# Feed-forward's column chains in two halves, moved beside attention and beside feed-forward

## The chip, the cores and the metric

The kernel runs on one core of a Trainium2 chip. The metric is device time in microseconds, the median of several executions. The core's engines work side by side, each through its own instructions in order, and wait for one another on semaphores: TensorE (PE, matmuls and transposes; its weight loads are PEld), VectorE (DVE), ScalarE (ACT), GpSimd (POOL) and SyncE (SP), which issues the DMAs here.

## The reference, cut to what matters

A stack of four layers runs on x of 4 x 512 tokens with 256 features. Only the first, a hyperbolic transformer block, is touched. After attention it computes, for every token (a row), with `c` columns of one number per token:

```python
a = expmap0(logmap0(attn) @ w_o + b_o)       # output product
x = mobius_add(x, expmap0(gate_a * logmap0(a)))      # first residual
u = expmap0(layer_norm(logmap0(x)) * scale + shift)
h = expmap0(logmap0(u) @ w_f1 + b_f1)
f = expmap0(logmap0(h) @ w_f2 + b_f2)
x = mobius_add(x, expmap0(gate_f * logmap0(f)))      # second residual
out = x + input
```

`expmap0`, `logmap0` and `mobius_add` scale a row by functions (tanh, arctanh, inverse square root, quotients) of its norm and of dot products. In the kernel a norm and the factors are columns, and the rows are scaled by them.

## The kernel before, in words

Tokens are 16 tiles of 128 (4 batches of 4 tiles; a tile is 128 partitions x 256 features). Factors stand in `C`, [128, 24, 16]: 24 kinds of column, one entry per tile. A *link* is one small VectorE instruction on such columns; each waits for the one before (`link`, L65). Where a step needs an inverse square root, VectorE signals (`ask`, L71), ScalarE answers with Ln and Exp (`rsqrt`, L106), and VectorE refines the answer with three links (`newton`, L81). A tanh needs another table set of ScalarE than exp and ln: one table load before it and one after (L1018, L1019).

`project_to_heads`, `attend` and `feed_forward` are three blocks, one after the other. A block ends when all engines have ended it.

`attend` walks 64 groups, 16 for each batch. In every group TensorE makes scores for the next group (L557), does work of the batch before (`between`) and multiplies the probabilities with v (L570); ScalarE takes two exponentials of 1024 columns (L673); VectorE copies and divides. The finishing of batch i - 1 (turning, normalizing, output product, gain, dot products) stands between the groups of batch i. The last batch is finished after the loop, alone: attention's tail.

`feed_forward` begins with the chains of the first residual for all 16 tiles at once (`mobius(0, ...)`, L1086 to L1105): scaling of all tiles on ScalarE (L1024), `move` (L1111) and statistics (L1120) on VectorE, the layer norm's chain (`norm_columns`, L137), centring and modulation (L1127, L1132), squares on ScalarE (L991), the clamp. SyncE loads the weights at the start of the block (L927, into `ff_out`'s memory); ScalarE rounds them to fp32r (L1029) and GpSimd subtracts for the low parts (L1194). TensorE waits for both low parts before anything else.

Then come four batches. In each, ScalarE scales the four tiles (L1041), TensorE turns them, ScalarE copies the high and VectorE the low part (L1044, L1143). TensorE makes the hidden rows of tiles 0 to 3 (L964), VectorE adds the bias (L1148), TensorE turns a tile's hidden rows (L954), ScalarE copies them high (L1051), VectorE low (L1159), TensorE multiplies (L975), VectorE copies out (L1153). ScalarE also squares the hidden rows (L991). The tiles go through in steps, one tile each: turn j + 1, multiply j.

After the fourth batch the chains of the second residual run for all tiles: clamp, bias (L1172), squares, gain (L1077), squares and dot products (L1082), tanh, scaling (L1024), move, adding the input (L1180). TensorE turns the result tile by tile (L941), two banks of PSUM, and ScalarE copies it out (L1000). The next block is the second layer, a recurrent one.

The order on every engine is the order in which the code is written; no planner is involved.

Of the kernel before, what the change touches and what calls it, by code (L numbers as in the profile page):

```python
# [2 lines left out]

# [4 lines left out]
ALU = mybir.AluOpType  # L8
# [8 lines left out]
P = 128  # L17
# [43 lines left out]
def vector_columns(dve, step, ready, done, at):  # L61

    count = {"step": 0, "ready": 0, "done": 0}
# [33 lines left out]
def scalar_columns(act, step, ready, done, at):  # L97

    count = {"step": 0, "ready": 0}
# [36 lines left out]

def norm_columns(dve, columns, c, BS, MV, meanwhile=None):  # L137

    link, ask, answered, newton, _clamp, _count = columns
    mean, var = MV[:, 0, :], MV[:, 1, :]  # L140

    link(dve.tensor_tensor(mean, BS[:, :, 1], BS[:, :, 4], ALU.add))
    link(dve.tensor_scalar(mean, mean, 0.5, None, ALU.mult))
    link(dve.tensor_tensor(c(16), BS[:, :, 1], BS[:, :, 4], ALU.subtract))
    link(dve.tensor_tensor(c(16), c(16), c(16), ALU.mult))
    link(dve.tensor_tensor(var, BS[:, :, 2], BS[:, :, 5], ALU.add))
    link(dve.tensor_scalar(var, var, 1.0 / D, None, ALU.mult))
    link(dve.scalar_tensor_tensor(var, c(16), 0.25, var, ALU.mult, ALU.add))
    link(dve.tensor_tensor(c(21), mean, mean, ALU.mult))
    link(dve.tensor_tensor(c(21), c(21), var, ALU.add))  # L150
    link(dve.tensor_scalar(c(22), c(21), float(D), None, ALU.mult))
    ask(dve.tensor_scalar(c(0), c(22), EPS2, None, ALU.max))
    if meanwhile:
        meanwhile(0)
    newton(c(1), c(0), c(16))
    link(dve.tensor_tensor(c(2), c(0), c(1), ALU.mult))
    ask(dve.tensor_scalar(c(2), c(2), MAX_TANH, None, ALU.min))

    link(dve.tensor_tensor(c(16), c(2), c(2), ALU.mult))
    link(dve.tensor_scalar(c(17), c(16), 1.0 / 15, None, ALU.mult))  # L160
    for odd in (13, 11, 9, 7, 5, 3):
        link(dve.scalar_tensor_tensor(c(17), c(17), 1.0 / odd, c(16), ALU.add, ALU.mult))
    link(dve.scalar_tensor_tensor(c(17), c(17), 1.0, c(2), ALU.add, ALU.mult))
    link(dve.tensor_scalar(c(18), c(2), 0.25, None, ALU.is_lt))
    answered()
    link(dve.tensor_tensor(c(3), c(3), c(4), ALU.subtract))
    link(dve.scalar_tensor_tensor(c(17), c(3), -0.5, c(17), ALU.mult, ALU.add))
    link(dve.tensor_tensor(c(17), c(17), c(18), ALU.mult))
    link(dve.scalar_tensor_tensor(c(17), c(3), 0.5, c(17), ALU.mult, ALU.add))
    link(dve.tensor_tensor(c(17), c(17), c(1), ALU.mult))  # L170

    link(dve.tensor_tensor(c(16), c(17), c(17), ALU.mult))
    link(dve.tensor_tensor(c(16), c(16), var, ALU.mult))
    ask(dve.tensor_scalar(c(5), c(16), 1e-6, None, ALU.add))
    if meanwhile:
        meanwhile(1)
    newton(c(6), c(5), c(16))
    link(dve.tensor_tensor(c(18), c(17), c(6), ALU.mult))
# [258 lines left out]
def attend(nc, w_o, b_o, ada, X, QKV, HF, C, XU, ident, squared):  # L437
# [5 lines left out]
    with ExitStack() as ctx:  # L443
# [3 lines left out]
        def sem(name):  # L447
            return ctx.enter_context(nc.semaphore(name))
# [10 lines left out]
        OT = sb("o_t", [P, 4, S])  # L459
        SSH = sb("o_ss", [P, NT, H])  # L460
# [61 lines left out]
        with nc.Block() as block:  # L522
# [124 lines left out]
            def c(n):  # L647
                return C[:, n, 0:NT]
# [5 lines left out]
            def _(act):  # L654
# [12 lines left out]
                for g in range(G):  # L667
# [1628 lines left out]
```

## Time and profile before

| | us |
|---|---|
| median of 3 runs | 2257.31 (2255.86 to 2257.5) |
| the profiled execution | 2259.86 |
| its span, first to last instruction | 2258.1 |
| PE, PEld busy | 2053.8, 1654.1 |
| DVE, ACT, POOL busy | 1572.1, 833.3, 9.3 |
| mean granted TensorE clock | 0.72 |

The page gives shares over the whole span. The stages differ much, so windows of the trace say more: they give the busy time of each engine between two points of the span. The timeline gives the instructions in order, with the idle time of the engine ahead of one in brackets and who ended it. In the timeline "x4" groups four instructions alike, and its time is from the first start to the last end.

### The profile page before, as it was taken

To read this page: it belongs to the slowest core of one execution; us is meant where nothing else is said; L and a number is where in the kernel's file an instruction comes from. 1 tells how busy PE (TensorE), PEld (TensorE's weight loads), DVE (VectorE), ACT (ScalarE), POOL (GpSimd) and SP (SyncE) were. 2 spreads that over 40 slices of the span, in tenths; PEclk is the share of its full clock that TensorE was granted. 3 is DMA by queue.
4 is the path that set the end of the run, shared out by engine and by line. 5 is a ranking of instruction groups with operands and counts; after the bars stand their busy time and mean duration, and the time that the engine had idled before them with its cause. 6 is when DMAs were issued, how large, how long until landed. Compare 5 with 4: busy or idle time off the path is not lost. (4 is left out here: it accounts for less than half of the span.)

```text
span 2258.1 us, 77535 instructions
## 1 busy us (share of the span) xinstructions
PE 2053.8 (91%) x31937; PEld 1654.1 (73%) x31937; DVE 1572.1 (70%) x8502; ACT 833.3 (37%) x2939; POOL 9.3 (0%) x6
## 2 busy tenths in 40 slices
PE   6799924952999999999999999999899999999998
PEld 3423313851899999999999999999777777678887
DVE  5756476456788888888888888887565555665665
ACT  2386743444222222222222222222221221265664
POOL 0000010000000000000000000000000000000000
PEclk9899966985555555555555555555599999999999
DMA  2000010001000000000000000000100000021320
GB/s 101 8 1 1 1 49 1 1 0 52 8 13 13 8 13 13 13 9 13 13 13 8 13 13 8 9 4 4 40 1 1 0 1 1 1 66 47 107 80 38
DMA packets 25594, 44.57 MB, mean 20 GB/s; under 512 B 4244, under 2 KB 17172, under 8 KB 24984
## 3 DMA queue, kind: packets, MB, share of 16 engines
q1 hardware_dynamic: 25240, 39.62, 5.4%
q8 instruction: 250, 4.10, 0.7%
q14 instruction: 104, 0.85, 0.1%
HBM read 37.52 MB, written 2.10 MB: 18 GB/s over the span
## 5 line engine op out<-in xcount | busy, mean ns | idle before, releaser
L1351 PE MATMUL gate_sums<-reset_parts,u_parts 128*128 128x4 f16 x6144 | 280.2, 170 | 2.8 <-DVE reset_parts L1533 0.9
L1351 PE MATMUL gate_sums<-fresh_parts,u_parts 128*128 128x4 f16 x6144 | 279.6, 169 | 1.8 <-DVE fresh_parts L1547 0.4
L1351 PEld LDWEIGHTS gate_sums<-fresh_parts,u_parts 128*128 128x128 f16 x6144 | 236.7, 106 | 53.5 <-DVE fresh_parts L1547 1.3
L1331 PE MATMUL gate_sums<-x_parts,w_x_parts 128*128 128x64 bf16 x2304 | 267.6, 230 | 0.0
L1351 PEld LDWEIGHTS gate_sums<-reset_parts,u_parts 128*128 128x128 f16 x6144 | 237.8, 107 | 29.7 <-DVE reset_parts L1533 4.6
L1408 ACT ACTIVATE r_gate<-gate_sums 128x8 f32<-128x8 f32 x512 | 91.0, 178 | 442.6 <-PE gate_sums L1351 442.6
L1351 PE MATMUL gate_sums<-state_parts,u_parts 128*128 128x4 f16 x6144 | 252.5, 168 | 0.0
L1351 PE MATMUL gate_sums<-kept_parts,u_parts 128*128 128x4 f16 x6144 | 245.2, 168 | 0.0
L1351 PEld LDWEIGHTS gate_sums<-state_parts,u_parts 128*128 128x128 f16 x6144 | 220.7, 105 | 0.0
L1351 PEld LDWEIGHTS gate_sums<-kept_parts,u_parts 128*128 128x128 f16 x6144 | 202.9, 105 | 14.9
L1413 ACT ACTIVATE candidate<-gate_sums 128x8 f32<-128x8 f32 x512 | 91.0, 178 | 218.0 <-PE gate_sums L1351 218.0
L1331 PEld LDWEIGHTS gate_sums<-x_parts,w_x_parts 128*128 128x128 bf16 x2304 | 156.3, 115 | 0.0
L1737 ACT ACTIVATE activated<-ps 128x512 f32<-128x512 f32 x96 | 57.4, 598 | 257.2 <-PE ps L1670 257.2
L673 ACT ACTIVATE probs<-ps_attn 128x1024 f32<-128x1024 f32 x128 | 124.0, 1021 | 42.6 <-PE ps_attn L557 40.9
L2199 DVE TENSOR_TENSOR hidden_low<-activated,hidden_high 128x512 fp32r<-128x512 f32 x96 | 66.1, 690 | 103.4 <-ACT activated L2068 103.1
L1547 DVE TENSOR_TENSOR fresh_parts<-z_scaled,candidate 128x8 f16<-128x8 f32 x512 | 85.3, 167 | 75.8 <-ACT candidate L1413 12.0
L1533 DVE TENSOR_TENSOR reset_parts<-r_gate,states 128x8 f16<-128x8 f32 x512 | 85.5, 167 | 64.9 <-ACT r_gate L1408 58.7
L1692 PE MATMUL ps<-hidden_part,l_more_weights_high 128*128 128x512 f32 x384 | 123.9, 404 | 1.3 <-DVE hidden_part L1850 1.3
L1410 ACT ACTIVATE z_gate<-gate_sums 128x8 f32<-128x8 f32 x512 | 91.0, 178 | 90.1 <-PE gate_sums L1351 90.0
L1541 DVE TENSOR_SCALAR z_scaled<-z_gate,scales 128x8 f32<-128x8 f32 x512 | 115.1, 225 | 0.0
L1536 DVE TENSOR_TENSOR reset_parts<-reset_state,reset_parts 128x8 f16<-128x8 f32 x512 | 85.8, 168 | 17.8
L1550 DVE TENSOR_TENSOR fresh_parts<-fresh,fresh_parts 128x8 f16<-128x8 f32 x512 | 85.2, 166 | 18.0
(444 smaller groups left out, 3994.0 us busy)
## 6 DMA issues: line engine op xcount, KB each, us to landing
e_weights_raw<-in_l SPq DMA_DIRECT2D x16, 1024.0 KB, 7.5
next_weights<-in_l SPq DMA_DIRECT2D x28, 256.0 KB, 2.7
x_tokens<-in_x SPq DMA_DIRECT2D x1, 2048.0 KB, 12.1
ff_out<-in_l SPq DMA_DIRECT2D x2, 1024.0 KB, 6.3
next_raw<-in_l SPq DMA_DIRECT2D x2, 1024.0 KB, 7.2
out_t<-xt SPq DMA_DIRECT2D x2, 1024.0 KB, 3.9
w_ada_sb<-in_l SPq DMA_DIRECT2D x1, 1536.0 KB, 6.6
w_qkv_sb<-in_l SPq DMA_DIRECT2D x1, 768.0 KB, 13.5
```

The lines of the kernel that those rows point to most:

```text
L673: act.activation(PR[:, m % 4, :, :], PS[:, 2 * (m % 3):2 * (m % 3) + 2, :], ACT.Exp, scale=1.0 / math.sqrt(HD)).then_inc(probs_ready, 1)
L1331: pe.matmul(gate(half, g)[:, :, m, :], Wx[:, wp, k, w], XP[:, half, xp, k, :].rearrange("p (t b) -> p t b", b=B), start=False, stop=False, ...
L1351: mm = pe.matmul(out[:, m, :], U[:, u, k, w], parts[:, part, k, :], start=False, stop=last, skip_group_check=True)
L1408: act.activation(R[:], gate(half, 1)[:, t, :, :], ACT.Sigmoid, scale=1.0 / SUMS).then_inc(r_ready, 1)
L1410: act.activation(Z[:], gate(half, 0)[:, t, :, :], ACT.Sigmoid, scale=1.0 / SUMS)
L1413: act.activation(CAND[:], gate(half, 2)[:, t, :, :], ACT.Tanh, scale=1.0 / SUMS).then_inc(n_ready, 1)
L1533: dve.tensor_tensor(RP[:, 0, :, :], R[:], old, ALU.mult).then_inc(ra_ready, 1)
L1536: dve.tensor_tensor(RP[:, 1, :, :], RH[:], RP[:, 0, :, :], ALU.subtract).then_inc(rb_ready, 1)
L1541: dve.tensor_scalar(ZS[:], Z[:], factor_h, None, ALU.mult).then_inc(zs_ready, 1)
L1547: dve.tensor_tensor(ZP[:, 0, :, :], ZS[:], CAND[:], ALU.mult).then_inc(za_ready, 1)
L1550: dve.tensor_tensor(ZP[:, 1, :, :], ZN[:], ZP[:, 0, :, :], ALU.subtract).then_inc(zb_ready, 1)
L1692: mm = pe.matmul(PS[:, OUT + f, :], w[wp][:, e, m, f * P:f * P + P], HP[hp][:, u % 3, :], start=(u == 0 and wp + hp == 0), stop=(u == NU - ...
```

## The change: what it does

- The chains of the first residual are cut in two halves, tiles 0 to 7 (`FirstVector`, `FirstScalar` with 0, HALF) and 8 to 15 (`rest`). The first half runs in `attend`: its pieces stand after the other work of groups 0 to 14 of the last batch and within the tail. The second half runs in `feed_forward` beside batches 0 and 1.
- The second residual's chains for tiles 0 to 7 run beside batches 2 and 3, those for tiles 8 to 15 after the last batch. Each piece stands between two steps (`beside(i, n)` on VectorE; a list in the loop on ScalarE).
- SyncE loads both weights in `attend`, once the tangents of batch 1 are turned, into the dead memory of QKV, which now lives on through feed-forward and also holds x1, the hidden rows and the output.
- GpSimd has no part: VectorE subtracts for the low parts. ScalarE copies W1 after the first batch's clamped tiles and W2 after its transposed copies. TensorE waits for each low part only where it is used.
- ScalarE, no longer VectorE, copies the products out, after the step's high part.
- At the end TensorE turns into four banks, and the copies of tiles 0 to 7 stand among ScalarE's work for the second half.
- `attend` and `feed_forward` allocate their semaphores under `cleanup_on_exit`, as `project_to_heads` does, which clears them behind a barrier of all engines.

The code of the pieces is that of before (`norm_columns` and `mobius` cut into functions), on 8 columns instead of 16. The diff, cut to its core:

```diff
 def attend(...)  # sync
+                sp.wait_ge(attn_turned, 2 * NT)
+                for n, w in enumerate((w_f1, w_f2)):
+                    raw = QKV[:]...
+                    sp.dma_start(raw, w.rearrange("(k p) n -> p k n", p=P)).then_inc(ff_in[n], 16)
 # attend, scalar, in the loop over groups (i batch, n group)
+                    if i == LAST and n == 0:
+                        half.length()
+                    if i == LAST and n == 2:
+                        half.gained()
+                    if i == LAST and n == 4:
+                        half.tangent()
+                    if i == LAST and 7 <= n < 11:
+                        half.scale(2 * n - 14)
+                        half.scale(2 * n - 13)
+                    if i == LAST and n == 13:
+                        half.norm()
+                    if i == LAST and n == 14:
+                        half.logs()
+                half.spread()
                 for j in range(NT):
                     square_o(B - 1, j)
                 rsqrt(HR[:], SSH[:], LT[:])
+                for t in range(4):
+                    half.square(t)
                 rsqrt(c(1), c(0), c(20))
+                for t in range(4, HALF):
+                    half.square(t)
+                half.clamp()
 # attend, vector, in the loop and behind it
+                    if i == LAST and n == 0:
+                        dve.wait_ge(dotted, 2 * HALF)
+                        half.ask_length()
+                    if i == LAST and n == 2:
+                        half.ask_gained()
+                    if i == LAST and n == 4:
+                        half.ask_tangent()
+                    if i == LAST and n == 6:
+                        half.ask_scale()
+                    if i == LAST and 8 <= n < 12:
+                        for t in (2 * n - 16, 2 * n - 15):
+                            half.move(t)
+                        for t in (2 * n - 16, 2 * n - 15):
+                            half.stats(t)
+                    if i == LAST and n == 12:
+                        half.ask_norm()
+                    if i == LAST and n == 14:
+                        half.ask_logs()
+                        half.series()
                 copy_o(G // 4 - 1)
+                half.ask_spread()
...
                 ask_heads(i)
+                half.factor()
+                for t in range(4):
+                    half.centre(t)
+                for t in range(4):
+                    half.modulate(t)
                 ask_rows()
+                for t in range(4, HALF):
+                    half.centre(t)
+                for t in range(4, HALF):
+                    half.modulate(t)
                 tangents(i)
+                half.ask_clamp()
+                half.clamp()
 # feed_forward, scalar: a batch
                 for i in range(B):
+                    if i % 2 == 0:
+                        act.wait_ge(residual.u_clamped, i // 2 + 1)
                     for j in range(NT):
+                        act.activation(US[:, j, :], U[:, i * NT + j, :], ACT.Copy, ...)
+                    if i == 0:
+                        act.wait_ge(ff_in[0], 16)
+                        act.activation(W1[0][:], F1, ACT.Copy).then_inc(w_high, 1)
...
                     for j in range(NT):
                         t = i * NT + j
                         square_hidden(t)
                         act.wait_ge(h_turned, t + 1)
                         if j >= 2:
                             act.wait_ge(ff_mm, t - 1)
                         act.activation(HTR[0][:, j % 2, :], PS[:, 4:6, :]..., ACT.Copy).then_inc(h_high, 1)
+                        if j:
+                            copy_out(t - 1)
+                        if (i, j) == (0, 0):
+                            rest.gained()
+                        elif (i, j) == (0, 1):
+                            rest.tangent()
+                        elif (i, j) == (0, 2):
+                            for n in range(HALF, W):
+                                rest.scale(n)
...
+                        elif i == 2 and j < 2:
+                            for n in range(4 * j, 4 * j + 4):
+                                square_out(n)
...
+                        elif (i, j) == (2, 3):
+                            for n in range(HALF):
+                                square_gained(n)
+                        elif (i, j) == (3, 0):
+                            tangent(0, HALF)
+                        elif (i, j) == (3, 1):
+                            arrive()
+                            for n in range(HALF):
+                                scale(n)
+                    copy_out(i * NT + NT - 1)
 # feed_forward, vector: a batch
                     for j in range(NT - 1):
                         add_bias(j)
+                        beside(i, j)
+                    low_hidden(0)
                     add_bias(NT - 1)
+                    beside(i, 3)
+                    for j in range(1, NT):
+                        low_hidden(j)
+                        beside(i, j + 3)
-            @block.gpsimd
-            def _(pool):
-                for n, (w, (high, low)) in enumerate(((F1, W1), (F2, W2))):
-                    pool.wait_ge(w_high, n + 1)
-                    pool.tensor_tensor(low[:], w, high[:].bitcast(F32), ALU.subtract).then_inc(w_low, 1)
```

`beside(i, n)`, by batch and place: batch 0: length, W2's low part, gained, tangent, scale, four moves and four statistics, the same again and the norm's first chain. Batch 1: logs, series, nothing, spread, factor with four centrings and modulations, four more of each, clamp. Batch 2: clamp's request, clamp and two bias adds, two, four, length, its clamp and eight gains, eight dot products. Batch 3: gained, tangent, nothing, scale, four moves, four moves, eight input adds.

## Rows read from the trace of the kernel before

**Rows 1.** Windows: stretch, length, busy us of PE, PEld, DVE, ACT, POOL, clock, DMA, GB/s.

```profile
240.00:292.00 52.00, 48.44 (x348) 16.14 (x344) 27.29 (x102) 36.80 (x44) 0.00 (x0) 1.00 0.00 1
292.00:315.30 23.30, 9.31 (x40) 7.69 (x40) 16.00 (x63) 4.14 (x13) 0.00 (x0) 0.77 0.00 0
315.30:368.80 53.50, 0.00 (x0) 0.00 (x0) 44.56 (x135) 24.76 (x67) 9.14 (x2) 0.50 0.15 52
368.80:484.30 115.50, 111.23 (x736) 100.94 (x736) 52.80 (x80) 45.35 (x80) 0.00 (x0) 0.97 0.00 1
484.30:537.20 52.90, 10.39 (x32) 4.62 (x32) 36.28 (x127) 36.46 (x105) 0.00 (x0) 0.54 0.00 0
225.50:228.90 3.40, 3.00 (x16) 0.75 (x16) 2.65 (x11) 1.83 (x3) 0.00 (x0) 0.55 0.00 0
```

**Rows 2.** Timeline: start us, us, engine, line, instruction xcount [idle before <-releaser].

```profile
291.31 0.69 DVE L729 COPY o_t<-ps_attn 128x512 f32<-128x512 f32 x1
...
315.29 1.28 ACT L985 ACT_TABLE_LOAD   x1 [10.85 <-PEq L522]
...
333.43 9.28 DVE L1111 SCALAR_TENSOR_TENSOR x<-x_tokens,cols,xt 128x256 f32<-128x256 f32 x4
...
368.79 1.70 ACT L1041 ACTIVATE u_clamped<-xt,cols 128x256 f32<-128x256 f32 x4 [1.00 <-DVEq L1136]
...
369.44 1.09 PE L941 MATMUL ps_ff<-ident,u_clamped 128*128 128x128 f32 x4 [60.05 <-ACT u_clamped L1041]
...
535.89 1.27 ACT L1000 ACTIVATE xt<-ps_ff 128x256 f32<-128x256 f32 x2 [0.18 <-PE ps_ff L941]
...
537.87 0.38 SPq L1296 DMA_DIRECT2D u_h_sb<-in_l  x1
```

**Rows 3.** Timeline of the chain stretches, one row for each price.

```profile
319.30 1.28 ACT L1018 ACT_TABLE_LOAD   x1
...
320.83 1.28 ACT L1019 ACT_TABLE_LOAD   x1
...
326.34 1.40 DVE L1120 BATCH_NORM_STATS2 bn_ff<-x 128x6 f32<-128x256 f32 x4
...
327.66 1.66 DVE L1111 SCALAR_TENSOR_TENSOR x<-x_tokens,cols,xt 128x256 f32<-128x256 f32 x4
...
330.53 3.69 ACT L1029 ACTIVATE w_f_high<-ff_out 128x2048 fp32r<-128x2048 f32 x2
...
348.43 1.22 DVE L162 SCALAR_TENSOR_TENSOR cols<-cols 128x16 f32<-128x16 f32 x6
...
487.31 0.42 ACT L991 ACTIVATE junk_act_ff<-ff_out 128x256 f32<-128x256 f32 x1
...
487.91 0.42 ACT L991 ACTIVATE junk_act_ff<-ff_out 128x256 f32<-128x256 f32 x1
```

**Rows 4.** Timeline of attention batch 2, a wait of ScalarE.

```profile
218.39 1.94 ACT L673 ACTIVATE probs<-ps_attn 128x1024 f32<-128x1024 f32 x2 [0.28 <-PE ps_attn L557]
...
221.04 1.94 ACT L673 ACTIVATE probs<-ps_attn 128x1024 f32<-128x1024 f32 x2 [0.72 <-PE ps_attn L557]
...
225.07 0.20 ACT L110 ACTIVATE cols<-cols 128x4 f32<-128x4 f32 x1 [2.09 <-DVE cols L755]
...
225.90 1.94 PE L570 MATMUL ps_attn<-probs,v_ones 128*32 128x512 f32 x8 [2.24 <-DVE o_t L729]
...
229.67 1.94 ACT L673 ACTIVATE probs<-ps_attn 128x1024 f32<-128x1024 f32 x2 [2.34 <-PE ps_attn L557]
```

**Rows 5.** Timeline of one step of a feed-forward batch.

```profile
388.08 1.23 DVE L1159 TENSOR_TENSOR hidden_t_low<-ps_ff,hidden_t_high 128x1024 fp32r<-128x1024 f32 x1 [0.64 <-ACT hidden_t_high L1051]
...
389.69 1.04 PE L954 MATMUL ps_ff<-ident,hidden 128*128 128x128 f32 x8
...
390.76 1.02 ACT L1051 ACTIVATE hidden_t_high<-ps_ff 128x1024 fp32r<-128x1024 f32 x1 [1.69 <-PE ps_ff L954]
...
391.82 1.23 DVE L1159 TENSOR_TENSOR hidden_t_low<-ps_ff,hidden_t_high 128x1024 fp32r<-128x1024 f32 x1 [1.50 <-ACT hidden_t_high L1051]
```

More of the change, by code:

```diff
@@ L134, in head_factors, with norm_parts @@
                                   sums[:, 1, :].unsqueeze(2).broadcast_to([P, n, H]), ALU.mult, ALU.min))
-def norm_columns(dve, columns, c, BS, MV, meanwhile=None):
+def norm_parts(dve, columns, c, BS, MV):
     link, ask, answered, newton, _clamp, _count = columns
     mean, var = MV[:, 0, :], MV[:, 1, :]
[L142 to L178, printed above, removed]
@@ new lines, with __init__, length, gained @@
+class FirstScalar:
+    def __init__(self, act, r, columns, a, z):
+        self.act, self.r, self.tiles = act, r, range(a, z)
+        self.arrive, self.rsqrt, _count = columns
+        self.c = lambda n: r.C[:, n, a:z]
+    def length(self):
+        self.rsqrt(self.c(10), self.c(9), self.c(20))
+    def gained(self):
+        self.rsqrt(self.c(13), self.c(12), self.c(20))
+    def tangent(self):
+        self.arrive()
+        self.act.activation(self.c(15), self.c(14), ACT.Tanh).then_inc(self.r.cols_done, 1)
+        self.act.preload_act_table_set("natural_log_exp_and_others")
+    def scale(self, t):
+        r = self.r
+        if t == self.tiles[0]:
+            self.arrive()
+        self.act.activation(r.XU[:, t, :], r.XU[:, t, :], ACT.Copy, scale=r.C[:, 5, t:t + 1]).then_inc(r.scaled, 1)
+    def norm(self):
+        self.rsqrt(self.c(1), self.c(0), self.c(20))
+    def logs(self):
+        self.arrive()
+        self.act.activation(self.c(3), self.c(2), ACT.Ln, scale=1.0, bias=1.0)
+        self.act.activation(self.c(4), self.c(2), ACT.Ln, scale=-1.0, bias=1.0).then_inc(self.r.cols_done, 1)
+    def spread(self):
+        self.rsqrt(self.c(6), self.c(5), self.c(20))
+    def square(self, t):
+        r = self.r
+        self.act.wait_ge(r.u_ready, t + 1)
+        if t:
+            self.act.wait_ge(r.u_squared, t)
+        self.act.activation(r.junk[:], r.XU[:, t, :], ACT.Square, accum_out=r.C[:, 7, t:t + 1]).then_inc(r.u_squared, 1)
+    def clamp(self):
+        self.rsqrt(self.c(8), self.c(7), self.c(20))
@@ L985, in _ @@
                 act.preload_act_table_set("natural_log_exp_and_others")
-                arrive, rsqrt, count = scalar_columns(act, act_step, cols_ready, cols_done, at)
-                def squares(i, j, rows, column, before):
-                    act.wait_ge(squared, i * NT + j + before + 1)
-                    act.activation(JKA[:, 0:rows.shape[-1]], rows, ACT.Square,
-                                   accum_out=C[:, column, bass.ds(i * NT + j, 1)]).then_inc(squared, 1)
-                def tiles(src, i, j):
-                    return src[:, bass.ds(i * NT + j, 1), :].rearrange("p a d -> p (a d)")
@@ new lines, in _, with square_hidden, copy_out @@
+                arrive, rsqrt, count = columns
+                rest = FirstScalar(act, residual, columns, HALF, W)
+                def square_hidden(t):
+                    act.wait_ge(h_out, 2 * (t + 1))
+                    if t:
+                        act.wait_ge(h_squared, t)
+                    act.activation(JKH[:], HB[:, t % NT, :], ACT.Square, accum_out=C[:, 7, t:t + 1]).then_inc(h_squared, 1)
+                def copy_out(t):
+                    act.wait_ge(ff_mm, t + 1)
+                    act.activation(FO[:, t, :], bank(t % NT, 0, D), ACT.Copy).then_inc(ff_copied, 1)
@@ L1134, in _, with c, ask_out @@
-                dve.wait_ge(squared, 2 * W + 1)
-                clamp(c(7), c(8), c(19), c(16))
-                dve.sem_inc(u_clamp, 1)
-                dve.wait_ge(loads, 64)
-                for i in range(B):
+                rest = FirstVector(dve, residual, columns, HALF, W)
+                def c(n, a, z):
+                    return C[:, n, a:z]
+                def ask_out(a, z):
+                    dve.wait_ge(h_squared, z)
+                    ask(dve.tensor_scalar(c(7, a, z), c(7, a, z), EPS2, None, ALU.max))
```

619 lines of the change are left out of this document (426 added, 193 removed).

## The prediction

> **What bounds the kernel now.** I read the windows first. From 240 to 292 us (the last attention batch) TensorE is busy 48.4 of 52.0 us at full clock. From 315.3 to 368.8 it does nothing: VectorE is busy 44.6 of 53.5 us and ScalarE 24.8. From 368.8 to 484.3 TensorE is busy 111.2 of 115.5, VectorE only 52.8 and ScalarE 45.4. From 484.3 to 537.2 TensorE does 10.4 us of transposes [rows 1]. So there are two holes, 53.5 and 52.9 us, in which chains of small column instructions run alone, and beside the matmuls two engines are half idle. The timeline gives the edges: the block's table load starts at 315.3, the first clamped tile at 368.8, TensorE after an idle 60.05 us at 369.4, the last transposed copies end at 537.2 and the next block issues its first load at 537.9 [rows 2]. What follows (1720 us to the end of the span) is not touched.
>
> **Prices.** A chain link costs 0.21 us (six in 1.22 and the step to the next). Four moves take 1.66, 1.6 where the next group overlaps, and four statistics 1.32 from start to start; I count gains, centrings, modulations and bias adds, of the moves' kind and shape, at 0.40 each. A squared tile on ScalarE costs 0.60 from start to start. A tanh with its two table loads costs 1.28 + 0.25 + 1.28 = 2.8. Two 2048-column weight copies on ScalarE take 3.69, 1.85 each [rows 3]. VectorE's 2048-column difference isn't in the trace: by the 1.23 for 1024 columns [rows 5] it is at least 1.2, and at most the 9.28 of rows 2; I take 2.3, twice the 1024-column row less one start-up, as it is nearest.
>
> **Step 1, the first hole goes: -52.1.** The column work of tiles 0 to 7 moves into attention, that of 8 to 15 into the first two feed-forward batches. The weight loads move into attention batch 2, where SyncE's queue holds nothing else, and they are wanted some 100 us later, so they cost nothing; without that lead ScalarE would wait for them ahead of its first transposed copy. What is left of 53.5 us is one table load, 1.4 us. Among what goes are four moves that took 9.28 us instead of 1.66 while GpSimd ran [rows 2].
>
> **Step 2, the last attention batch grows: +12.4.** ScalarE has 15.2 us free here [rows 1], and gets 8.1 us of work; VectorE 24.7 free and 17.7 of work. By busy time both fit, and 0 is the lower end. But both run in order, and ScalarE is one group ahead of VectorE, so whenever ScalarE waits for a chain link issued in the same group the next exponentials wait too. Such a wait is in the trace: before 225.07 ScalarE waited 2.09 us, TensorE then 2.24, and two groups took 229.67 - 221.04 = 8.6 us [rows 4] where two as long as the one before (2.65) would be 5.3: 3.3 lost. Walking group by group: in group 0 VectorE makes the length's link only behind a copy and a divide that wait for TensorE's transposes, so ScalarE's two instructions end 2.8 us after the next pair of exponentials was due. TensorE's slack takes some back, and the pair after it is 1.7 late (+1.7); in group 2 an 8-link chain (1.65) stands behind a divide and a sum, +4.9; group 4's tanh and table loads (2.8) go straight into ScalarE's time, +7.1 with the slack used up; eight scalings (3.2) in groups 7 to 10 fall where ScalarE is back to back, +10.1; 0.9 is regained; groups 13 and 14 wait for the 11-link and the 5-link chain, +12.2. VectorE's last copy, at 291.3 now [rows 2], comes at 303.7. Upper end: five waits at 3.3 plus 2.8, about 20.
>
> **Step 3, attention's tail grows: +7.8.** Twelve links (2.5), sixteen half-modulating instructions (6.3) and a clamp (about 1.3) enter a 23.3 us stretch whose VectorE is busy 16.0 [rows 1]. The last copies of attention wait about 0.9 for the clamp in ScalarE's queue. 2.5 + 6.3 + 1.3 - 3.2 + 0.9 = 7.8, the 3.2 being the waits filled with what overlaps there. Bounds 3 and 10.
>
> **Step 4, feed-forward grows: +30.4.** Its start: ScalarE copies W1 (1.85) ahead of the transposed copies and VectorE subtracts (2.3) ahead of its own, so the first matmul starts 7.1 instead of 3.4 us after the first clamped tile: +3.8. The boundaries: copy_out now sits on ScalarE behind TensorE's last product, and the next clamped tiles stand behind it; now they are made under the products. Copy 0.4, four tiles 1.7, minus overlap: +2 at each of three, and 1.0 more where the clamp chain of tiles 8 to 15 is awaited. The steps: now a step takes 391.82 - 388.08 = 3.74 us, all of it TensorE's; the transposes start at 389.69, the high part at 390.76, the low part ends at 393.05, and TensorE wants it at 389.69 + 3.74 = 393.43, only 0.4 later [rows 5]. In the new order ScalarE waits for the products (2.9), copies out (0.45), does a piece of column work, squares (1.25), copies high (1.05), and VectorE takes low (1.25): that is 4.05 against 3.8 with no piece, so nearly every microsecond of a piece is late by itself. An example, batch 2, second step: products of tile 0 end at 433.1; copy out to 433.6, four squares to 436.0, hidden square to 437.25, high to 438.3, low to 439.6, where TensorE had finished tile 1 at 437.4: 2.2 late. The large ones are: batch 0 tanh 2.8 and eight scalings 3.3; batch 1 four and four squares with VectorE's 4.0 of factor, centre and modulate; batch 2 squares 2.4, 2.4 and 4.8; batch 3 tanh 2.8 and scalings 3.3. Walked step by step the batches take 42.4 (with the start), 33.6, 35.1 and 34.7 us, 145.8 where 115.5 is now. Lower end 8 (only start and boundaries), upper 40.
>
> **Step 5, the last hole shrinks: -22.6.** Eight tiles instead of sixteen remain: clamp 1.8, bias adds 3.3, squares 4.8 behind four transposed copies (2.6) put first, length 0.9, gains 3.2, squares 4.8 partly behind four more copies, then tanh and scale chain 5.3, scalings, moves and the last eight copies 8.4. Summed with overlaps 30.3 against 52.9. Bounds 27 and 35.
>
> **Step 6, the clock: +9; barriers: +1.** After the 2.24 us gap [rows 4] TensorE ran from 225.5 to 228.9 at a granted clock of 0.55 [rows 1], nearly all of it at the lower level, 1.2 GHz. My walk has gaps of 1.7 to 4 us: three in attention, one or two per feed-forward batch and three boundaries. Twice the time for work of 3.4 us is 1.7 lost. Counting half of the gaps at 1.6 each, where nothing else is later, 2.7 + 5.6, and 0.8 for a later rise at the start; bounds 0 and 20. Freeing semaphores in two more blocks with a barrier: I take 1 (bounds -0.5 and 2; the nearest rows are the two at the next block's edge, 537.2 to 537.9 [rows 2]).
>
> The profiled execution took 2259.86 with a span of 2258.09; the median shown is 2257.31. -52.1 + 12.4 + 7.8 + 30.4 - 22.6 = -24.1; + 9.1 + 1 = -14.0. Span 2244, median 2243.
>
> **The skill against this.** The pair of table loads shows 1.28 us each, the second right behind the tanh [rows 3]. The Trainium skill (ScalarE: Activation LUTs, "What ACT_TABLE_LOAD costs") adds a drain of about 1380 ns to each switch. This trace doesn't show it. By that rule each of the three tanhs beside TensorE costs 2.76 us more by its figure, an estimate from that page: 2251. And the Trainium skill (TensorE: Matmul & The Clock Gate, "HAM oscillation — how this bites in real kernels") warns that waits between bursts of matmuls let the clock fall each time; the trace agrees in kind with the one fall cited.
>
> **Rivals.** (a) The chains hide. The busy shares speak for it: VectorE and ScalarE have over 60 us each free beside feed-forward [rows 1]. Then attention costs 0, the tail 7.8, feed-forward 8 and the rest 1: 2257 - 52 - 23 + 17 = 2199. Against it: the 0.4 us of slack [rows 5] and the wait priced in rows 4. (b) Slower: the clock stays low through feed-forward. Its 111.2 us of TensorE at 0.97 [rows 1] are 216 at half clock, where I count 152 for the stage: 2243 + 64 = 2307. It decides once TensorE spends 28 us more than I count at half clock, since each costs 0.5. Against it: dense stretches of 8 us per batch remain, and after the fall at 225.5 the clock reads 1.00 from 240 on [rows 1]. (c) No change: the growth of steps 2 to 4 is 65 us, not 50.6, because the waits of steps not walked singly add up: 2257. For it: each wait in rows 4 cost more than its own length; against it: the walk counts both queues already. (d) Each table load holds ScalarE for as long again, 1.28 more, six loads beside TensorE's work: 2243 + 7.7 = 2251. Against it: the second load starts 1.53 after the first, which leaves 0.25 for the tanh and nothing for a pause [rows 3].
>
> **How the numbers follow.** Forecast 0.61, (a) 0.12, (b) 0.10, (c) 0.14, (d) 0.03. The likeliest gives the time, 2243. Below 0.2% (4.5 us) this kernel's measurement can't tell a change from none. Faster: 0.58 of the forecast, (a), (d) and 0.02 of (c), 0.75. Same: 0.03 of the forecast and 0.09 of (c), 0.12. Slower: (b) and 0.03 of (c), 0.13. The range 2222 to 2260 reaches half into (a), takes in (c), and leaves (b) out.
>
> **What would show it.** The first clamped tile near 340 instead of 369; TensorE's last product near 492 (484 now); the last transposed copy near 523; exponentials of the last batch waiting for VectorE's cols; ScalarE's hidden_t_high late after squares and scalings; short stretches of half clock in feed-forward. If the last product comes near 450, steps 2 and 4 are wrong and (a) holds; if TensorE's clock reads below 0.7 over the stage, (b).

## The result, and the profile after

The changed kernel takes 2227.45 us (median of four runs, 2226.46 to 2228.16) against 2256.59 for the kernel before beside it (2255.05 to 2257.5). The ratio is 0.9871, 95% interval 0.9854 to 0.9888: 29.1 us less, where I forecast 14 less. The sign and the range hold; the size was half of what came.

The windows of the changed kernel. The four rows are the last attention batch, attention's tail, feed-forward and the last hole; they answer to [rows 1].

```profile
237.60:301.50 63.90, 57.15 (x348) 18.58 (x344) 40.08 (x166) 43.28 (x63) 0.00 (x0) 0.93 0.04 14
301.50:332.90 31.40, 10.76 (x44) 8.47 (x40) 26.48 (x103) 8.59 (x33) 0.00 (x0) 0.66 0.00 1
334.20:478.50 144.30, 118.53 (x736) 104.46 (x736) 93.54 (x248) 80.07 (x185) 0.00 (x0) 0.93 0.02 5
478.50:508.40 29.90, 7.98 (x33) 4.05 (x32) 19.96 (x76) 23.66 (x66) 0.00 (x0) 0.59 0.00 1
```

TensorE's 53.5 us without work are gone as a stage. Feed-forward is 144.3 us instead of 115.5, VectorE is busy for 93.5 of them (52.8 before) and ScalarE for 80.1 (45.4). The last hole, to the next block's first load, is 29.9 instead of 53.7 (to the last transposed copy 28.4 instead of 52.9). The granted clock of feed-forward reads 0.93 where it was 0.97.

The timeline, for the edges that [rows 2] gave:

```profile
302.43 0.69 DVE L942 COPY o_t<-ps_attn 128x512 f32<-128x512 f32 x1
...
332.90 1.28 ACT L1225 ACT_TABLE_LOAD   x1 [10.40 <-PEq L626]
...
334.19 1.71 ACT L1280 ACTIVATE u_clamped<-xt,cols 128x256 f32<-128x256 f32 x4
...
334.76 1.11 PE L1176 MATMUL ps_ff<-ident,u_clamped 128*128 128x128 f32 x4 [8.32 <-ACT u_clamped L1280]
...
478.22 0.28 PE L1211 MATMUL ps_ff<-w_f_low,hidden_t_high 128*128 128x256 f32 x1
...
502.00 4.86 ACT L1273 ACTIVATE xt<-ps_ff 128x256 f32<-128x256 f32 x8
...
508.44 0.38 SPq L1663 DMA_DIRECT2D u_h_sb<-in_l  x1
```

The first clamped tile follows the block's table load directly (334.19; I had said near 340), TensorE's last product ends at 478.5 (near 492), the last transposed copy at 506.9 (near 523).

Where the added work is late, first in attention, as ScalarE's waits for a column link that VectorE has not made yet:

```profile
249.23 0.21 ACT L111 ACTIVATE cols<-cols 128x8 f32<-128x8 f32 x1 [2.43 <-DVE cols L242]
...
257.62 0.21 ACT L111 ACTIVATE cols<-cols 128x8 f32<-128x8 f32 x1 [3.68 <-DVE cols L252]
...
293.09 0.21 ACT L111 ACTIVATE cols<-cols 128x8 f32<-128x8 f32 x1 [3.79 <-DVE cols L154]
...
297.94 0.21 ACT L321 ACTIVATE cols<-cols 128x8 f32<-128x8 f32 x1 [2.58 <-DVE cols L159]
```

These are the waits that [rows 4] let me expect, 12.5 us in four. And in feed-forward, at the end of batch 2:

```profile
440.62 0.38 ACT L1238 ACTIVATE qkv<-ps_ff 128x256 f32<-128x256 f32 x1 [1.84 <-PE ps_ff L1211]
...
445.52 0.36 ACT L1238 ACTIVATE qkv<-ps_ff 128x256 f32<-128x256 f32 x1
445.79 1.69 ACT L1280 ACTIVATE u_clamped<-xt,cols 128x256 f32<-128x256 f32 x4
...
446.34 0.83 PE L1176 MATMUL ps_ff<-ident,u_clamped 128*128 128x128 f32 x4 [1.54 <-ACT u_clamped L1280]
```

ScalarE waits 1.84 us for the products of tile 2, copies them, squares eight tiles of column work, and only then copies tile 3 (whose products ended at 444.8) and makes the next clamped tiles, for which TensorE waits.

For all comparisons below I cut each profile at four marks: the last exponentials ahead of the added work (group 48), the first clamped tile, the last product's end, and the next block's first load. Us between the marks, then the median of the runs:

| kernel | attention and hole | feed-forward | last hole | the rest | median |
|---|---|---|---|---|---|
| before | 123.6 | 115.4 | 53.7 | 1720.2 | 2256.6 |
| changed | 91.4 | 144.3 | 29.9 | 1716.2 | 2227.5 |
| changed, again (e0) | 89.9 | 144.4 | 29.9 | 1716.3 | 2226.8 |
| e2 pieces one group later | 87.2 | 144.8 | 29.7 | 1718.4 | 2224.7 |
| e3 copies one tile later | 91.4 | 133.4 | 29.9 | 1716.8 | 2216.3 |
| e4 gaps filled | 89.9 | 141.5 | 30.0 | 1718.6 | 2226.0 |
| e5 no tanh beside TensorE | 87.3 | 143.8 | 30.2 | 1718.3 | 2226.1 |
| e6 second chain behind | 91.3 | 136.7 | 45.9 | 1718.2 | 2236.6 |
| e7 e2 and e3, series later | 87.3 | 133.4 | 29.7 | 1717.3 | 2215.3 |
| e8 before, no GpSimd | 121.1 | 115.2 | 53.5 | 1717.7 | 2254.9 |
| e9 first chain ahead | 115.8 | 133.1 | 30.0 | 1719.2 | 2243.3 |
| e10 e7 and W1 on VectorE | 86.1 | 131.6 | 29.9 | 1717.9 | 2212.3 |
| e11 e3 and W1 on VectorE | 91.4 | 130.0 | 29.7 | 1717.4 | 2214.1 |

"The rest" (behind the last hole) is the same code in all of them and scatters over 4.0 us. The code ahead of group 48 is the same too, and that group's last exponentials come anywhere from 242.3 to 246.0. So of the 33.4 us between the two profiles the 4.0 behind feed-forward and the 2.4 ahead of group 48 are not shown to be the change's. The stages that it touches give -27.1 us (first profile) or -28.4 (e0) against before, and the medians -29.1.

The attention stage itself has two readings for equal code: 91.3 to 91.4 where group 48 came at 242.3 to 242.8 (changed, e3, e6, e11), and 89.9 where it came at 245.2 or 245.3 (e0, e4). No run says why. A difference in this column is worth that much less when the two kernels stand at different places.

### The profile page after: what moved, and what is told of

Same layout as the page of the kernel before. It is cut to its first block and busy times, and to the rows that moved or that the text cites. A ratio compares the mean times of both kernels' runs of the same rounds, so it can differ in the third digit from the quotient of the medians.

```text
span 2224.7 us, 77719 instructions
## 1 busy us (share of the span) xinstructions
PE 2064.1 (93%) x31937; PEld 1659.4 (75%) x31937; DVE 1576.7 (71%) x8588; ACT 841.5 (38%) x2979; POOL 0.2 (0%) x4
## 5 line engine op out<-in xcount | busy, mean ns | idle before, releaser
L1908 DVE TENSOR_SCALAR z_scaled<-z_gate,scales 128x8 f32<-128x8 f32 x512 | 115.4, 225 | 0.0
L1921 DVE TENSOR_TENSOR state_parts<-states,state_parts 128x8 f16<-128x8 f32 x512 | 85.5, 167 | 17.8
```

The lines of the kernel that those rows point to most:

```text
L1908: dve.tensor_scalar(ZS[:], Z[:], factor_h, None, ALU.mult).then_inc(zs_ready, 1)
```

## The experiments

**e0, the changed kernel again.** No edit.

> The changed kernel once more, with nothing edited, as the yardstick of the next three. Theory A: the 2.4 us by which the last attention batch came early in the changed kernel (its exponentials of group 47 at 242.8 instead of 245.2) and the 4.0 us by which everything behind feed-forward was shorter, in code that the change does not touch, are scatter of one profiled execution: here the stretch behind feed-forward (508.4 to the end, 1716.2 then) comes out anywhere from 1715 to 1720, and the median is 2227 +- 1.5. Rival B: the change moved them (other addresses, another state at the hand-over): both come out as in the first profile, within 0.5 us.

2226.83 us (2225.54 to 2228.16). The exponentials came at 245.22, as before the change, so the early 2.4 us were scatter (A). Feed-forward and the last hole repeat to 0.1 us. The rest repeated at 1716.3, as B says, but the later kernels with the same code there read up to 1719.2: this run alone does not settle it, and all thirteen profiles together say scatter.

**e4, TensorE's gaps filled.**

```diff
+def fill(n, to=6):
+    for _ in range(n):
+        pe.transpose(bank(to, 256, 384), ident[:], ident[:])
 for j in range(NT):
+    if j == 0: fill(8)
+    if j == 2: fill(6 if i else 16, 4)
     pe.wait_ge(us_ready, i * NT + j + 1)
...
 def turn_hidden(j):
+    fill({(0,2): 8, (0,3): 14, (1,3): 10, (2,3): 10, (3,2): 10, (3,3): 8}.get((i, j), 0))
```

> The changed kernel with transposes of the identity in TensorE's gaps of feed-forward (8 ahead of each batch, 16 or 6 between its second and third clamped tile, 8 to 14 ahead of the hidden tiles that it waits longest for), about three quarters of each gap, into bank columns that nobody reads, so that its clock does not fall there. Theory A: the half-clock stretches behind the gaps cost almost nothing, since ScalarE's and VectorE's queues set the pace right behind them: granted clock of feed-forward 0.97 or more instead of 0.93, first clamped tile to last product 143 to 145 us as now (144.3 and 144.4 in two profiles), time 2226 to 2228. Rival B: each fall costs what my prediction charged, 1.6 us for about half of them, and the walk of the queues was too high by as much: the stage takes 138 to 140 and the time is 2221 to 2223.

2225.97 us (2225.84 to 2227.1), 0.9 less than e0, inside the scatter. By batch, e0 first, then e4 (windows, one row per batch; the last two of e0 are the head of its batch 2, in stretches of 3.4 us):

```profile
335.10:376.20 41.10, 31.48 (x184) 27.83 (x184) 26.39 (x64) 22.58 (x41) 0.00 (x0) 0.83 0.04 15
376.20:410.50 34.30, 29.74 (x184) 26.04 (x184) 23.95 (x71) 17.64 (x48) 0.00 (x0) 0.95 0.00 1
410.50:445.90 35.40, 29.55 (x184) 25.87 (x184) 22.64 (x62) 20.34 (x58) 0.00 (x0) 0.95 0.00 1
445.90:479.60 33.70, 27.92 (x184) 24.78 (x184) 20.58 (x53) 19.53 (x42) 0.00 (x0) 1.00 0.00 1
411.90:415.30 3.40, 2.20 (x10) 1.67 (x11) 1.01 (x3) 2.32 (x7) 0.00 (x0) 0.74 0.00 0
415.30:418.70 3.40, 3.40 (x13) 2.72 (x12) 0.60 (x2) 0.14 (x1) 0.00 (x0) 0.75 0.02 5
```

```profile
335.20:376.20 41.00, 35.71 (x228) 31.85 (x227) 26.41 (x64) 22.60 (x40) 0.00 (x0) 0.92 0.04 15
376.20:408.90 32.70, 30.73 (x210) 27.32 (x209) 23.86 (x70) 17.61 (x48) 0.00 (x0) 1.00 0.01 2
408.90:443.00 34.10, 30.93 (x211) 27.35 (x210) 22.56 (x62) 20.24 (x57) 0.00 (x0) 1.00 0.00 1
443.00:476.70 33.70, 31.40 (x217) 27.96 (x214) 20.57 (x53) 19.58 (x41) 0.00 (x0) 1.00 0.00 1
```

The clock is full in batches 1 to 3 and 0.92 in batch 0. Batches 1 and 2 are 1.6 and 1.3 us shorter, batches 0 and 3 are not: 2.9 us in the stage, between the theories. So a fall at the head of a batch costs what I charged, about 1.5, but there were two that counted, not three and a half, and the stage with every fall in it (144.4) was still shorter than my walk without one (145.8). This rests on one profile of each kernel; the medians alone would not show it. The Trainium skill (TensorE: Matmul & The Clock Gate, "HAM oscillation — how this bites in real kernels") warns of such falls; the runs agree that they come, and put their whole price here at 2.9 us.

**e2, ScalarE's pieces one group later in the last attention batch.**

```diff
-if i == LAST and n == 0: half.length()
-if i == LAST and n == 2: half.gained()
-if i == LAST and n == 4: half.tangent()
-if i == LAST and n == 13: half.norm()
-if i == LAST and n == 14: half.logs()
+if i == LAST and n == 1: half.length()
+if i == LAST and n == 3: half.gained()
+if i == LAST and n == 5: half.tangent()
+if i == LAST and n == 14: half.norm()
+if i == LAST and n == 15: half.logs()
```

(and VectorE's series in group 15 instead of 14)

> In the last attention batch ScalarE takes five of its pieces one group later (length at group 1, gained 3, tangent 5, norm 14, logarithms 15; VectorE's series at 15), so that VectorE has made the link when ScalarE comes to it. Nothing is left out. Theory A (step 2 of the prediction: the batch grows by ScalarE's waits, since it runs one group ahead of VectorE): the waits of 2.43, 3.68 and 3.79 us ahead of exponentials go, what stays is the work itself (tanh 2.8, eight scalings 3.2); the last pair of exponentials comes 6 to 8 us earlier relative to the batch's first, time 2219 to 2222. Rival B: the batch grows because the added work does not fit beside the exponentials in ScalarE and VectorE, wherever it stands: it stays within 1.5 us, time 2225.5 to 2228.

2224.72 us (2224.02 to 2227.43), 2.1 less than e0; the ranges overlap, and the time lies between what A and B say. The timeline of e2, ScalarE's waits and VectorE's copy:

```profile
255.88 0.21 ACT L111 ACTIVATE cols<-cols 128x8 f32<-128x8 f32 x1 [0.92 <-DVE cols L252]
...
292.72 0.21 ACT L321 ACTIVATE cols<-cols 128x8 f32<-128x8 f32 x1 [0.66 <-DVE cols L159]
...
295.58 1.17 DVE L166 SCALAR_TENSOR_TENSOR cols<-cols 128x8 f32<-128x8 f32 x6
...
297.20 0.69 DVE L942 COPY o_t<-ps_attn 128x512 f32<-128x512 f32 x1
...
299.40 0.21 ACT L111 ACTIVATE cols<-cols 128x8 f32<-128x8 f32 x1 [6.38 <-DVE cols L180]
```

The waits went, as A says (3.68 became 0.92, 2.58 became 0.66, and those of 2.43 and 3.79 are gone), and the last exponentials came 6.0 us earlier after group 48 (47.7 instead of 53.7). But VectorE's last copy came only 3.2 earlier and the first clamped tile 2.7: VectorE now stood with its series ahead of that copy, and ScalarE waits 6.38 for its link behind it (4.55 in e0). Against the first profile, whose group 48 came at the same place as e2's, the three differences are 7.7, 4.8 and 4.2: the same picture. ScalarE's waits had hidden that VectorE was nearly as late.

**e7, both reorderings, the series behind the copy.** The edits of e2 and e3, and:

```diff
-if i == LAST and n == 14: half.ask_logs(); half.series()
+if i == LAST and n == 14: half.ask_logs()
...
 copy_o(G // 4 - 1)
+half.series()
 half.ask_spread()
```

> Both reorderings together: ScalarE's attention pieces one group later and its product copies one tile later, and VectorE's ten-link series behind its last copy of attention instead of ahead of it (in the run with the pieces one group later it stood from 294.8 to 297.2, right ahead of that copy, which was 3.2 us earlier where the exponentials were 6.0 earlier). Nothing is left out. Theory A: attention's last copy was held by the series, so now most of the 6.0 arrives: 2226.8 - 11 - 4 to 6 = 2210 to 2212. Rival B: VectorE's work is the bound of attention's end, and the series costs there what it saved before: 2226.8 - 11 - 2.5 = 2213 to 2215.

2215.31 us (2212.1 to 2219.69), a spread of 7.6 us; the median lies 0.3 above B's range and 3.3 above A's. Attention and hole take 87.3, as in e2: VectorE's last copy came 53.5 us after group 48 instead of 54.8, but the first clamped tile no earlier. The stage speaks for B: at attention's end VectorE's queue is the bound, and what leads the copy or follows it is the same work.

**e3, the products copied one tile later.**

```diff
-if j:
-    copy_out(t - 1)
+if j >= 2:
+    copy_out(t - 2)
...
-copy_out(i * NT + NT - 1)
+if i + 1 < B:
+    scale_u(i + 1)
+copy_out(i * NT + NT - 2)
+copy_out(i * NT + NT - 1)
```

(and TensorE waits ahead of tile 0's hidden product for two copies fewer, for those ahead of tile 1's)

> In feed-forward ScalarE copies the products of tile t-2 instead of t-1 in each step, so it never waits for TensorE there and takes its piece of column work in that time; the clamped tiles of the next batch are made ahead of the last two copies, and TensorE's first hidden product of a batch waits only for the first two copies. Nothing is left out. Theory A (step 4: the steps and boundaries are late because ScalarE waits 1.8 us per step for the products with the piece, the square and the copy high behind it): four batches take 126 to 134 us instead of 144.3, time 2210 to 2217. Rival B: what is late is the sum of ScalarE's and VectorE's work (80 and 94 us busy) with links between them, or contention, so order matters little: 141 to 144 us, time 2224 to 2228.

2216.32 us (2215.65 to 2218.22), 10.5 less than e0; feed-forward 133.4 instead of 144.4, at the upper end of A. The timeline of e3, ScalarE at the same place of batch 2 as above:

```profile
429.00 0.38 ACT L1240 ACTIVATE qkv<-ps_ff 128x256 f32<-128x256 f32 x1
...
433.89 1.69 ACT L1282 ACTIVATE u_clamped<-xt,cols 128x256 f32<-128x256 f32 x4
435.49 0.63 ACT L1240 ACTIVATE qkv<-ps_ff 128x256 f32<-128x256 f32 x2
```

No wait stands ahead of the copy, and the clamped tiles are ready before the last copies. The same busy times (93.3 and 79.4 us of VectorE and ScalarE) now cost 18 us over the kernel before instead of 29: the order, not the work, was 11 of the 29. A part of the 11 may be the clock's, which reads 0.96 over the stage instead of 0.93; by e4 that is 2.9 at most.

**e5, no tanh beside TensorE.**

```diff
-self.act.activation(self.c(15), self.c(14), ACT.Tanh)...
-self.act.preload_act_table_set("natural_log_exp_and_others")
+self.act.activation(self.c(15), self.c(14), ACT.Copy)...
```

(the same for the second residual's first half)

> Left out: the three tanhs that run beside TensorE (one in the last attention batch, two in feed-forward), each replaced by a copy of the same 8 columns, and with them their six table loads (3 x 2.6 us of ScalarE). The output is not the reference's. Theory A (a microsecond of ScalarE in these places is late by itself): the three groups that wait for them come 1.5 to 2.6 us earlier each, time 2219 to 2222.5. Theory B (what fills ScalarE there is hidden by the next wait): 2225 to 2228. Theory C (each table load holds ScalarE about as long again as its row shows, rival d of the prediction): 2211 to 2216.

2226.11 us (2225.51 to 2227.34), 0.7 less than e0: by the time B. The stages say more: attention and hole lost 2.6 us (89.9 to 87.3), all of the pair's two loads; batch 0 lost 1.7; batch 3, which has the third tanh, lost nothing. The rest read 2.0 more, which is scatter. And batches 2 and 3 were longer than in e0, at a lower clock, with the same gaps ahead of them:

```profile
405.40:442.00 36.60, 30.85 (x184) 26.79 (x184) 22.60 (x62) 20.27 (x57) 0.00 (x0) 0.91 0.00 1
442.00:477.00 35.00, 29.23 (x185) 25.94 (x184) 20.67 (x53) 16.93 (x39) 0.00 (x0) 0.95 0.00 1
408.80:412.20 3.40, 3.40 (x10) 2.81 (x11) 1.03 (x3) 0.77 (x2) 0.00 (x0) 0.50 0.02 5
412.20:415.60 3.40, 3.40 (x11) 2.67 (x10) 0.72 (x2) 0.00 (x0) 0.00 (x0) 0.66 0.00 0
```

In e0 batch 2 took 35.4 at 0.95, here 36.6 at 0.91; TensorE's two waits at its head are 1.43 and 1.18 in both, and behind them the clock is at 1.2 GHz (0.50) for a whole stretch and a part of the next here, and for two halves in e0 (0.74, 0.75). So how long the same gap lowers the clock differed between these two executions. Theory C is out by the time: in attention the pair cost what its two rows show, 2.6, against e0, whose group 48 came at nearly the same place; against the first profile it is 4.1. The Trainium skill (ScalarE: Activation LUTs, "What ACT_TABLE_LOAD costs") adds some 1380 ns of drain to each switch, which would have made it 5.3, an estimate from that page's figures; this run does not show it.

**e6, the second residual's chain behind the last product.** The pieces of batches 2 and 3 are gone from both queues, and the calls behind the loop run over all 16 tiles:

```diff
-ask_out(HALF, W)
-clamp_out(HALF, W)
-for t in range(HALF, W):
+ask_out(0, W)
+clamp_out(0, W)
+for t in range(0, W):
     add_bias_out(t)
```

> Undoes the half of the change that concerns the second residual: its chain runs for all 16 tiles behind the last product, nothing of it stands beside batches 2 and 3. The first residual stays split, the copies of the products stay on ScalarE. Theory A (steps 4 and 5 of the prediction): batches 2 and 3 fall from 35.4 and 33.7 to about 30 each (28.1 of TensorE's and a 2 us boundary), the stretch from the last product to the next block's first load grows from 29.9 to 52 to 54: 2227 - 9 + 23.5 = 2239 to 2243. Rival B: the two batches are long because of the boundaries and the copies, not of the pieces: they stay at 33 or more and the time is 2246 to 2250.

2236.57 us (2235.88 to 2238.46), 9.7 more than e0. Batches 2 and 3 and the last hole of e6, windows:

```profile
408.90:440.50 31.60, 29.00 (x184) 25.87 (x184) 12.30 (x20) 12.67 (x24) 0.00 (x0) 0.95 0.00 1
440.50:470.30 29.80, 27.71 (x185) 24.74 (x184) 11.79 (x18) 12.52 (x24) 0.00 (x0) 1.00 0.00 1
470.30:516.30 46.00, 8.78 (x33) 4.71 (x32) 35.13 (x124) 34.62 (x107) 0.00 (x0) 0.55 0.00 1
```

The batches fell to 31.6 and 29.8, as A says: the pieces made them long. The hole is 45.9 and not 52 to 54, and so the time is 2.4 under A's range. Its last copies differ from those of the kernel before; e6 first, then before:

```profile
507.39 7.57 ACT L1273 ACTIVATE xt<-ps_ff 128x256 f32<-128x256 f32 x16
```

```profile
533.71 1.33 PE L941 MATMUL ps_ff<-ident,x 128*128 128x128 f32 x4 [1.40 <-DVE x L1180]
534.41 1.30 ACT L1000 ACTIVATE xt<-ps_ff 128x256 f32<-128x256 f32 x2 [1.43 <-PE ps_ff L941]
```

Before, VectorE wrote the sums of four tiles, waited until TensorE had turned them, and TensorE waited 1.4 us for the next four: 24.6 us from the second table load (512.56) to the last copy's end (537.16). With the sixteen sums in sixteen places and four banks instead of two it is 17.1 (497.91 to 514.96). So of the 23.7 us that the last hole lost, 7.7 came with this new end (no run tells the places from the banks) and 16.0 from the split, which costs 7.7 in feed-forward.

**e8, the kernel before without GpSimd.**

```diff
+for n, (w, (high, low)) in enumerate(((F1, W1), (F2, W2))):
+    dve.wait_ge(w_high, n + 1)
+    dve.tensor_tensor(low[:], w, high[:].bitcast(F32), ALU.subtract)...
 norm_columns(dve, columns, c, BS, MV)
...
-@block.gpsimd
```

> The kernel before, with one edit: the weights' two low parts (2048 columns each) are subtracted on VectorE, right behind the statistics of the first hole, instead of on GpSimd. Theory A (step 1: GpSimd's 9.1 us of subtraction slowed four of VectorE's moves from 1.66 to 9.28 us, 7.6 more): these four take 1.7, VectorE gets two differences of 2.3, the first hole takes 53.5 - 7.6 + 4.6 = 50.5 and the time is 2253.5 to 2255.5 where before is 2257.3. Rival B: the four were slow because of ScalarE's two weight copies beside them: they still take 7 or more and the time is 2261 to 2263.

2254.86 us against 2257.18 beside it, ratio 0.9989 (0.998 to 0.9998). The timeline of e8, VectorE:

```profile
326.02 1.67 DVE L1111 SCALAR_TENSOR_TENSOR x<-x_tokens,cols,xt 128x256 f32<-128x256 f32 x4 [0.65 <-ACT xt L1024]
...
328.93 1.66 DVE L1111 SCALAR_TENSOR_TENSOR x<-x_tokens,cols,xt 128x256 f32<-128x256 f32 x4
...
337.71 4.49 DVE L1125 TENSOR_TENSOR w_f_low<-ff_out,w_f_high 128x2048 fp32r<-128x2048 f32 x2
```

No group of four moves is slow any more (a later one, from 331.82, takes 1.65 beside ScalarE's weight copies, 331.80 to 335.49): A. The hole is 50.3 instead of 53.5.

**e9, the first residual's chain whole, ahead of feed-forward.** All `half.` pieces leave attention, all `rest.` pieces leave the batches, and:

```diff
-rest = FirstScalar(act, residual, columns, HALF, W)
+rest = FirstScalar(act, residual, columns, 0, W)
+rest.length(); rest.gained(); rest.tangent(); ...; rest.clamp()
 for i in range(B):
```

> Undoes the half of the change that concerns the first residual: its chain runs for all 16 tiles between attention and feed-forward, nothing of it stands in the last attention batch or beside batches 0 and 1. Weights' loads in attention, no GpSimd, copies of the products on ScalarE and the split second residual stay. Theory A (steps 1 to 4): from the exponentials of group 48 to the first clamped tile 70 + 46 (the hole of 53.5 without the 7.6 that GpSimd cost) = 116 instead of 90, feed-forward 34 + 30.5 + 35.4 + 33.7 = 133.6 instead of 144.4: 2227 + 26 - 11 = 2242 (2239 to 2245). Rival B: the hole stays at 53 as in the kernel before: 2249 to 2252. Rival C: batches 0 and 1 stay long because of the boundary and the weights (38 or more and 33): 2246 to 2249.

2243.32 us (2242.63 to 2248.49): A, within 1.3 us. Windows of e9, the hole and batches 0 and 1:

```profile
312.90:358.80 45.90, 0.00 (x0) 0.00 (x0) 36.93 (x135) 21.19 (x65) 0.00 (x0) 0.50 0.05 15
358.80:393.40 34.60, 29.36 (x184) 26.16 (x184) 15.95 (x18) 15.86 (x26) 0.00 (x0) 0.86 0.00 1
393.40:423.10 29.70, 27.65 (x184) 24.75 (x184) 11.57 (x16) 12.52 (x24) 0.00 (x0) 1.00 0.00 1
```

The split of the first residual is worth 16.5 us by the medians, 14.6 by the two touched stages.

**e10 and e11, W1's parts on VectorE.**

```diff
-act.wait_ge(ff_in[0], 16)
-act.activation(W1[0][:], F1, ACT.Copy).then_inc(w_high, 1)
...
+dve.wait_ge(ff_in[0], 16)
+dve.tensor_copy(W1[0][:], F1).then_inc(w_high, 1)
 dve.wait_ge(w_high, 1)
```

> e7_both_series with one more edit: VectorE makes both parts of W1 (a copy and a difference) while it waits for the first transposed tile, so ScalarE's 1.9 us copy no longer stands between the clamped tiles and their copies. Nothing is left out. Theory A: feed-forward's first product of W1 comes 2 to 3 us earlier, stage 130.5 to 131.5 instead of 133.4, time 2212.5 to 2213.5 (e7 2215.3). Rival B: VectorE's copy and difference together take as long as the wait they replace (1.9 + 2.3 behind each other, now 2.3 + 2.3): no gain, 2215 to 2216.

> e3_copy_late with both parts of W1 made on VectorE; the attention pieces stand as in the changed kernel. Theory A: 2 to 3 us less than e3 (2216.3): 2213.3 to 2214.3. Compared with e10 it says what moving ScalarE's attention pieces is worth once more: 2.7 us by their stage (87.3 against 89.9 us), or nothing by the times (2215.3 against 2216.3), if what follows gives it back.

e10 takes 2212.26 us (2211.65 to 2213.38), ratio to before 0.9805 (0.9791 to 0.9818); e11 2214.11 (2212.94 to 2214.5). Theory A for both: feed-forward falls by 1.8 (against e7) and 3.4 us (against e3), where A said 2 to 3; e10's time is 0.2 under A's range, e11's within it. The timeline of e10, VectorE at the start of feed-forward:

```profile
329.29 1.23 DVE L1509 CAST w_f_high<-qkv 128x2048 fp32r<-128x2048 f32 x1 [0.89 <-PEq L626]
330.55 2.29 DVE L1511 TENSOR_TENSOR w_f_low<-qkv,w_f_high 128x2048 fp32r<-128x2048 f32 x1
```

Both parts are done at 332.8, 2.3 us after the first clamped tile; in the changed kernel VectorE only began the difference 3.5 us after it (337.73), and ended it at 5.8. e10 has the lowest median of all, 15 us under the changed kernel, but its range overlaps those of e7 and e11. What ScalarE's later attention pieces are worth beside e3's order stays open: e10's median lies 1.9 under e11's, which the scatter does not allow to be called a gain.

## Why the prediction was wrong, step by step

- **Step 1 (-52.1).** Right: from the block's table load to the first clamped tile 53.5 became 1.3, -52.2. e8 shows the part of GpSimd.
- **Step 2 (+12.4).** Right in size: VectorE's last copy came 57.96 us after group 48 in e0 and 59.64 in the first profile, 46.11 before, +11.9 and +13.5. The mechanism was half of it: without ScalarE's waits (e2) the first clamped tile gains only 2.7 (4.2 against the first profile), as VectorE's own queue is the next bound. The walk had VectorE's times in it, but named only ScalarE.
- **Step 3 (+7.8).** A little high: from that copy to the table load 24.0 became 30.5 and 30.6, +6.6.
- **Step 4 (+30.4).** 144.4 against 115.4, +29.0, with the clock's falls in it; without them (e4) +26.1, so the walk was 4.3 too high. By batch 40.9, 34.3, 35.4 and 33.7 where I walked 42.4, 33.6, 35.1 and 34.7. e3 confirms the mechanism: copying one tile later takes 11 us off.
- **Step 5 (-22.6).** From the last product to the last transposed copy 53.0 became 28.4, -24.6. Of this 7.7 is the new end of the block (e6), not the halving alone.
- **Step 6 (clock +9.1, barriers +1).** The clock term failed. I added "half of the gaps at 1.6 each, where nothing else is later" to a walk that already counted each queue's lateness. The price of one was right (1.3 and 1.6 in e4), the number was not: in feed-forward two, 2.9 us where I had 5.6 and 0.8 for the start. These 2.9 lie inside the 29.0 above, since the walk was too high by more. The barrier is about what I took: from the last copy to the next block's load 0.7 us before, 1.6 after, +0.9.

In sum the touched stages gave -28.4 (e0), where I had -14.0: 14.4 missed. The clock's 9.1, as a term on top of the walk, came out as nothing; 5.2 more are small misses of steps 1 to 5, each of which came out shorter than I had it; the barrier is 0.1. Split with e4's price, the same 14.4 are 3.5 of the clock in feed-forward, 2.7 charged to it in attention (what it did cost there lies in the growth measured for steps 2 and 3), 4.3 of step 4's walk, 3.8 of steps 1, 2, 3 and 5, and the barrier's 0.1. Against the first profile step 2 was 1.1 too low instead of 0.5 too high. The time lies 5 us inside the lower end of the range, an end that I had drawn towards rival (a), whose mechanism was wrong: that the range held is in part luck.

Rival (a) had the wrong mechanism, since the work was far from hidden (+29.0 in feed-forward, where it said 8); (b) and (c) are out by the time, and (d) by e5. What falls of the clock in attention and at its tail cost was not tried alone, so the 2.7 charged there are neither shown nor refuted by themselves.

## What to carry to other kernels

Where two engines' queues are walked instruction by instruction, a third engine's clock falls belong into the walk, at the places where that engine is the pace (the heads of two batches here, 2.9 us), and not on top of it for half of all gaps (5.6). After moving column work beside matmuls, ask of each instruction that waits what stands behind it in its queue: here one copy made a tile later gave 11 us, over a third of what the whole change gave. Taking one engine's waits away is worth only the distance to the next engine's lateness (6.0 us of exponentials became 2.7, or 7.7 became 4.2, by the profile compared with).

## What the runs showed of the hardware

- Behind the same gaps of TensorE (1.43 and 1.18 us), in a batch that the edit does not touch, two stretches of 3.4 us had a granted clock of 0.74 and 0.75 in e0 and of 0.50 and 0.66 in e5: batch 2 takes 35.4 or 36.6 us.
- GpSimd's two subtractions of 2048 columns, 9.1 us, held four of VectorE's moves for 9.28 us [rows 2]; on VectorE itself (e8) the two take 4.49 and the moves 1.66.
- A copy of 2048 columns to the matmul's format takes 1.23 us on VectorE (e10) and 1.89 on ScalarE (335.81 in the changed kernel).
- The stretch behind the last hole, equal code, read 1716.2 to 1720.2 us in 13 profiles; differences under 2 us between two kernels can't be argued from medians of four or five runs here, only from the touched stages, and attention's stage itself reads 89.9 or 91.4 for equal code.
